# Attention layers over sorted edges: four pre-activation banks, one bank for the masked maxima in two rounds, sums nine groups behind

## The edit

Tile t's pre-activation lies in bank t mod 4 (before: t mod 3). The masked logits of a batch use bank 4 alone, for two groups in each of two rounds (before: banks 3 and 4 in one step). The steps of a batch, by c mod 4, are now:

| work of a batch | before | after |
|---|---|---|
| TensorE, masked logits | both halves at 1 | first half at 1, second at 2 |
| VectorE, maxima over the mask | both at 2 | first at 2, second at 3 |
| VectorE, running maxima | 2 | 3 |
| TensorE, maxima at the edges | 2 | 3 |
| VectorE, exponents (two small operations) | 3 | 0 of the next batch, ahead of its finished logits |
| ScalarE, rescaling factors / weights | 2 / 3 | 3 / 0 of the next batch |

The weighted sums, their weights and the merges come nine groups behind the pre-activations in place of eight.

```diff
-LAG = 8
+LAG = 9
...
-STEPS_IN_BODY = 47
+STEPS_IN_BODY = 44
...
-                    if c % BAT == 2 and c >= BAT and b <= BATCHES:
+                    if c % BAT == 3 and c >= BAT and b <= BATCHES:
...
-                    if c % BAT == 3 and c >= BAT and b <= BATCHES:
-                        w, neg = Wt[:, span(i, 2 * SLOTS, UN * (b - 1), UN)], Wn[:, span(i, 2 * SLOTS, UN * (b - 1), UN)]
-                        act.wait_ge(s_we, lin(i, per, at))
+                    if c % BAT == 0 and c >= 2 * BAT and b - 1 <= BATCHES:
+                        w, neg = Wt[:, span(i, 2 * SLOTS, UN * (b - 2), UN)], Wn[:, span(i, 2 * SLOTS, UN * (b - 2), UN)]
+                        act.wait_ge(s_we, lin(i, per, at - 1))
...
                     for j in range(2):
                         t = 2 * c + j
-                        u, b = t % (2 * SLOTS), bank(t % 3)
-                        if t >= 3:
-                            if t % 4 == 2:
-                                pe.wait_ge(s_st, lin(i, 2 * SLOTS, COLS * k + NT + t - 3))
+                        u, b = t % (2 * SLOTS), bank(t % 4)
+                        if t >= 4:
+                            if t % 4 == 3:
+                                pe.wait_ge(s_st, lin(i, 2 * SLOTS, COLS * k + NT + t - 4))
                             else:
-                                pe.wait_ge(s_zd, lin(i, 2 * SLOTS * 3 // 4, ADDS * k + NT + (t - 3) // 4 * 3 + (t - 3) % 4 + 1))
+                                pe.wait_ge(s_zd, lin(i, 2 * SLOTS * 3 // 4, ADDS * k + NT + t // 4 * 3 + t % 4 - 2))
...
-                def masked_logits(i, b):
-                    for m in range(2):
-                        to = bank(3 + m)
...
+                def masked_logits(i, b, m):
+                    to = bank(4)
+                    if m:
+                        pe.wait_ge(s_mr, lin(i, SLOTS // BAT, BATCHES * k + b + 1))
+                    mmul(to, bigid, onehots(i, UN * b + 4 * m, 4), start=True, stop=False)
+                    mmul(to, negbig, onesb.unsqueeze(1).to_broadcast([P, 4, P]), start=False, stop=False)
+                    if m == 0:
+                        pe.wait_ge(s_ltc, lin(i, SLOTS // BAT, BATCHES * k + b + 1))
...
+                    last.then_inc(s_mx, 1)
...
@@ -968,8 +970,10 @@
                         if c % BAT == 0:
                             transposed_logits(i, b)
                         if c % BAT == 1:
-                            masked_logits(i, b)
+                            masked_logits(i, b, 0)
                         if c % BAT == 2:
+                            masked_logits(i, b, 1)
+                        if c % BAT == 3:
                             maxima_at_edges(i, b)
...
-                        v.tensor_tensor(zr[:, j ^ (c // 2 % 2), :], bank((2 * c + j) % 3), ring[u][:, 0:D], ALU.add).then_inc(s_zd, 1)
+                        v.tensor_tensor(zr[:, j ^ (c // 2 % 2), :], bank((2 * c + j) % 4), ring[u][:, 0:D], ALU.add).then_inc(s_zd, 1)
...
-                        logit(1, bank((2 * c + 1) % 3))
+                        logit(1, bank((2 * c + 1) % 4))
...
+                def maxima(i, b, m):
+
+                    dve.wait_ge(s_mx, lin(i, 2 * SLOTS // BAT, 2 * (BATCHES * k + b) + m + 1))
+                    return v.tensor_reduce(Ms[:, span(i, SLOTS, BAT * b + 2 * m, 2)], bank(4).rearrange("p (s t) -> p s t", s=2), AX.X, ALU.max)
+
                 def running_maxima(i, b):
 
                     at, at1 = span(i, SLOTS, BAT * b, BAT), span(i, SLOTS, BAT * b + 1, BAT)
-                    for m in range(2):
-                        dve.wait_ge(s_mx, lin(i, 2 * SLOTS // BAT, 2 * (BATCHES * k + b) + m + 1))
-                        do(v.tensor_reduce(Ms[:, span(i, SLOTS, BAT * b + 2 * m, 2)], bank(3 + m).rearrange("p (s t) -> p s t", s=2), AX.X, ALU.max))
-                    settle()
+                    do(maxima(i, b, 1))
+                    settle()
+                    dve.wait_ge(s_mr, lin(i, SLOTS // BAT, BATCHES * k + b + 1))
                     do(v.tensor_tensor(Ms[:, at], Ms[:, at], Lf[:, at], ALU.max))
...
                 def step(i, c):
                     b = c // BAT - 1
+                    if c % BAT == 0 and 1 <= b <= BATCHES:
+                        exponents(i, b - 1)
                     if 0 <= b < BATCHES:
                         if c % BAT == 0:
                             finished_logits(i, b)
                         if c % BAT == 2:
+                            maxima(i, b, 0).then_inc(s_mr, 1)
+                        if c % BAT == 3:
                             running_maxima(i, b)
-                        if c % BAT == 3:
-                            exponents(i, b)
                     if c < NSUP:
                         logits(i, c)
                     if c >= LAG:
```

More of the change, by code:

```diff
@@ L387, in build @@
         s_ae = sem("s_ae")
+        s_mr = sem("s_mr")
         s_as = sem("s_as")
@@ L734, in step @@
                                        ACT.Exp).then_inc(s_ax, 1)
-                    if c % BAT == 3 and c >= BAT and b <= BATCHES:
-                        w, neg = Wt[:, span(i, 2 * SLOTS, UN * (b - 1), UN)], Wn[:, span(i, 2 * SLOTS, UN * (b - 1), UN)]
-                        act.wait_ge(s_we, lin(i, per, at))
+                    if c % BAT == 0 and c >= 2 * BAT and b - 1 <= BATCHES:
+                        w, neg = Wt[:, span(i, 2 * SLOTS, UN * (b - 2), UN)], Wn[:, span(i, 2 * SLOTS, UN * (b - 2), UN)]
+                        act.wait_ge(s_we, lin(i, per, at - 1))
                         act.sem_inc(s_apass, 1)
                         act.activation(w, w, ACT.Relu).then_inc(s_ex, 1)
-                        act.wait_ge(s_ex, lin(i, 3 * per, 3 * at - 2))
+                        act.wait_ge(s_ex, lin(i, 3 * per, 3 * at - 5))
                         act.sem_inc(s_apass, 1)
                         act.activation(w, w, ACT.Exp, scale=-1.0).then_inc(s_ex, 1)
-                        act.wait_ge(s_ex, lin(i, 3 * per, 3 * at - 1))
+                        act.wait_ge(s_ex, lin(i, 3 * per, 3 * at - 4))
                         act.sem_inc(s_apass, 1)
                         act.activation(neg, w, ACT.Copy, scale=-1.0).then_inc(s_ex, 1)
-                        act.wait_ge(s_ex, lin(i, 3 * per, 3 * at))
+                        act.wait_ge(s_ex, lin(i, 3 * per, 3 * at - 3))
                     sup = c + 1 - LAG
@@ L928, in transposed_logits @@
                     mmul(bank(7, P)[0:3 * GT, :], lp, identb, start=True, stop=True).then_inc(s_lt, 1)
-                def masked_logits(i, b):
-                    for m in range(2):
-                        to = bank(3 + m)
[L933 to L941, removed]
+                def masked_logits(i, b, m):
[6 more added lines that the diff above has]
+                        pe.wait_ge(s_ltc, lin(i, SLOTS // BAT, BATCHES * k + b + 1))
+                    for j in range(4):
+                        col = SEL0 + 4 * m + j
+                        last = mmul(to[:, j * P:j * P + P], cb[0:3 * GT, col:col + 1].to_broadcast([3 * GT, P]), lpT[0:3 * GT, :],
+                                    start=False, stop=(j == 3))
+                    last.then_inc(s_mx, 1)
                 def maxima_at_edges(i, b):
```

## The program it belongs to

```python
for k in range(3):
    xl = x @ Wl[k] + bl[k]
    xr = x @ Wr[k] + br[k]
    ef = ea2 @ We[k]
    m = leaky_relu(xl[src2] + xr[dst2] + ef, 0.2)
    logit = m @ att[k]
    alpha = segment_softmax(logit, dst2)
    out = segment_sum(xl[src2] * alpha[:, None], dst2) + b_out[k]
    ...
```

## Where the time went without the edit

| what | value |
|---|---|
| time, median of 3 runs (lowest to highest) | 4358.33 us (4358.09 to 4359.63) |
| the profiled execution, its own time and its span | 4357.12 us, 4355.3 us |
| mean granted TensorE clock | 0.91 |
| PE busy | 3427.7 us (79%) |
| DVE busy | 2324.2 us (53%) |
| ACT busy | 1076.8 us (25%) |
| POOL busy | 874.0 us (20%) |
| PE, DVE, ACT, POOL busy in 820 to 880 us | 56.65, 49.88, 21.12, 26.62 us of 60 |

### One profiled run, no edit

The page is one execution under the profiler, slowest core; times in us unless marked ns, Lnnn a source line. Parts: engine busy times, 40 slices in busy tenths (PEclk is TensorE's granted clock), DMA queues, the critical chain, the costliest instruction groups (busy, mean ns, idle before and its releaser), DMA issues.

```text
span 4355.3 us, 53647 instructions
## 1 busy us (share of the span) xinstructions
PE 3427.7 (79%) x14083; PEld 2085.1 (48%) x14084; DVE 2324.2 (53%) x5733; ACT 1076.8 (25%) x2495; POOL 874.0 (20%) x919
## 2 busy tenths in 40 slices
PE   5106669997799977999829999997829992998998
PEld 2003335554355543555517777775416641664344
DVE  6116688886788876888741111111566526662233
ACT  0005513332033330333301111110316501661000
POOL 5760034441244412444220000001000000000000
PEclk9559989998899988999959999998969996998899
DMA  2010044441344422444245445452130102000000
GB/s 72 2 32 0 0 130 108 113 108 43 90 111 110 108 68 70 114 107 112 70 146 201 172 165 182 155 188 82 51 134 1 45 0 92 1 27 22 16 32 33
DMA packets 125808, 361.02 MB, mean 83 GB/s; under 512 B 18833, under 2 KB 23672, under 8 KB 124857
## 3 DMA queue, kind: packets, MB, share of 16 engines
q0 software_dynamic: 52320, 154.20, 13.6%
q1 hardware_dynamic: 73161, 201.62, 13.1%
q10 hardware_dynamic: 144, 3.28, 0.2%
HBM read 326.83 MB, written 32.03 MB: 82 GB/s over the span
## 4 chain that ended last, share of the span: by engine, by line
PE 39%; DVE 10%; issue 6%; ACT 2%; DMA 1%; POOL 1%; DVEq 0%; POOLq 0%; SPq 0%; ACTq 0%; PEldq 0%
PE PS L1096 11%; PE PS L1106 5%; PE PS L1153 5%; PE PS L1190 3%; PE PS L1197 3%; PE PS L957 3%; DVE RO L1739 2%; PE PS L919 2%; ACT RB L865 2%; PE PS L1163 2%; DVE RB L1764 1%; DVE RO L1726 1%; DVE RO L1758 1%; PE PS L923 1%; PE PS L920 1%
## 5 line engine op out<-in xcount | busy, mean ns | idle before, releaser
L651 POOL DMA_INDIRECT XRT<-xl_d,idxr x423 | 436.3, 1031 | 477.9 <-PE PS L957 378.9
L919 PE MATMUL PS<-XRT,RO 128*128 x1584 | 443.4, 390 | 44.7 <-issue 34.9
L1153 PE MATMUL PS<-RA,RB 128*128 128x257 f32 x1600 | 400.0, 395 | 60.7 <-DVE RB L1764 56.4
L957 PE MATMUL PS<-XRT,RW 128*128 128x257 f32 x1692 | 407.5, 382 | 23.3 <-DVE RA L1443 19.4
L957 PEld LDWEIGHTS PS<-XRT,RW 128*128 128x128 f32 x1692 | 317.4, 190 | 138.0 <-issue 64.7
L1153 PEld LDWEIGHTS PS<-RA,RB 128*128 128x128 f32 x1600 | 288.2, 191 | 172.2 <-DVE RB L1764 99.7
L1690 DVE TENSOR_TENSOR RA<-XRT,PS 128x256 f32<-128x256 f32 x136 | 57.3, 421 | 457.3 <-ACT XRT L818 457.3
L1371 DVE SCALAR_TENSOR_TENSOR RW<-RW,RB 128x512 f32<-128x512 f32 x396 | 261.7, 686 | 0.0
L1096 PE MATMUL PS<-XRT,RW 128*128 128x256 f32 x1152 | 251.7, 381 | 1.3 <-ACT XRT L812 1.3
L1443 DVE SCALAR_TENSOR_TENSOR RA<-RA,RW,PS 128x514 f32 x264 | 198.0, 750 | 98.3 <-PE PS L957 84.1
L919 PEld LDWEIGHTS PS<-XRT,RO 128*128 (+1 forms) x1584 | 147.8, 99 | 203.6 <-issue 63.6
(11 more groups left out here) (315 smaller groups left out, 4976.3 us busy)
## 6 DMA issues: line engine op xcount, KB each, us to landing
XRT<-in_L_ffn_w_down SPq DMA_DIRECT2D x17, 2048.0 KB, 9.2
RW<-in_L_ffn_w_gate SPq DMA_DIRECT2D x9, 2048.0 KB, 9.6
RW<-in_L_ffn_w_up SPq DMA_DIRECT2D x9, 2048.0 KB, 14.7
RA<-in_L_ffn_w_gate SPq DMA_DIRECT2D x8, 2048.0 KB, 9.9
RA<-in_L_ffn_w_up SPq DMA_DIRECT2D x8, 2048.0 KB, 14.6
XRT<-m_d SPq DMA_DIRECT2D x16, 640.0 KB, 8.9
y_d<-RB SPq DMA_DIRECT2D x17, 512.0 KB, 9.6
RW<-in_L_ffn_W SPq DMA_DIRECT2D x16, 512.0 KB, 4.7
```

Of the source, the lines that this page charges most:

```text
L651: pool.indirect_dma_start(ring[u % (2 * SLOTS)], None, table, bass.IndirectOffsetOnAxis(ap=index, axis=0)).then_inc(s_g[c % SLOTS], 16)
L919: mmul(b, onehots(i, t, 1), xr3f[:, bass.ds(n * (3 * D) + part * D, D)], start=(part == 0), stop=False)
L957: last = mmul(bank(5 + half, HS), wring[:, t % 4, :], ring[t % (2 * SLOTS)][:, HS * half:HS * half + HS], start=(j == 0), stop=(j == 1))
L1153: last = mmul(bank(4 * (g % 2) + j, C + 1), wts[c % 3][:, j * P:j * P + P], hx4[:, s, h, :], start=(s == 0), stop=(s == NT - 1))
```

## Timing with the edit

The kernel now needs 0.61% more time.

The changed kernel took 4383.87 us (median of 5 runs, 4383.49 to 4387.8) against 4358.33 us in the same series: a ratio of 1.0061, with a 95% interval of 1.0046 to 1.0075. It is slower by 25.5 us. The profiled execution took 4387.8 us, the longest of the five.

The account below looks back on a forecast made before the run. The prediction took TensorE's stream to bound the steady part. From 4358 us it added 11 us (7 for exponents at back edges, 4 for layer tails) and took off 8 us for small gaps: 4361 us, range 4332 to 4378 us.

Parts of the forecast that it names:

- What bounds the kernel: TensorE's stream: Steady part of a pass: TensorE's stream of columns bounds; a weighted sum's eight matmuls take 1.74 us, VectorE mostly waits for TensorE.
- A fourth bank and the mask in halves buy little.: Steady part: letting TensorE run ahead and VectorE start sooner takes no matmul away, so both buy little.
- The small gains: Small gaps of TensorE that a fourth bank and the spread mask may close, put at 8 us.
- rival way: Mutual-wait gaps, some 0.4 us in each of 66 batches, close; exponents' delay hidden: 4336 us; over 0.2% faster has chance 0.35.
- Some 0.4 us, 18 times, make at most 7 us more: Loop's back edge: exponents ahead of the logits TensorE awaits add some 0.4 us, over six passes and three layers.
- In the other batches the delay was covered: Batches away from the back edge: TensorE's own work should cover the exponents' 0.4 us.
- One more sum in the tail, one less in the steady part: 1.3 us for each layer, 4 us.: Layer ends, nine groups behind: one more sum at 3.02 us, one less at 1.74 us in the steady part.

## Review

### Why the prediction was wrong

The forecast was 4361 us, no change that counts. Measured were 4383.87 us, 25.5 us more than the 4358.33 us of before, and outside the forecast's upper bound of 4378 us.

The main cause is TensorE's idle at the back edge of the loop of 12 steps. The change put VectorE's exponents ahead of the finished logits that TensorE waits for, and the running maxima into the step before. The idle grew from 1.45 to 1.67 us to 2.44 us and more, and TensorE's clock then fell to half far more often, behind the same back edges: 24 stretches of 3.4 us in place of 8, at about 1.4 us each. With the exponents put behind the finished logits again (in a kernel with three banks) the time fell from 4381.93 to 4360.53 us; with the idle filled by eight matmuls whose results nobody uses, it fell from 4383.87 to 4361.46 us.

- **What bounds the kernel: TensorE's stream. Right.** No engine got more work, and every microsecond lost was one in which TensorE stood or ran at half clock.
- **"A fourth bank and the mask in halves buy little." Right for the bank, low for the rest.** Going back to three banks gave 4381.93 us, so the bank brings nothing measurable. The small gains were put at 8 us and were about 18 us: less its wait, and less 1.4 us for each half-clock stretch, a loop pass takes 56.2 us on average before and 55.0 us in the changed kernel, and there are 15 such passes. Some 12 us of it is one gap of TensorE of 0.8 us that stood behind the maxima at the edges in the batch after each back edge. This gap is gone in the changed kernel, also with three banks, but is still there in the kernel before with only the exponents and the lag changed. So it went with the mask in two rounds and the later steps that this brings; the two weren't tried apart. The 18 us lie between the forecast's 8 us and the 26 us of its rival way, in which small gaps close and the exponents stay hidden; that they stay hidden was wrong.
- **"Some 0.4 us, 18 times, make at most 7 us more": the first term that was mis-sized.** There are 15 back edges, and the waits grew by 43.5 - 22.6 = 20.9 us: 9.5 us at the ten of the first two layers and 11.4 us at the five of the third. The exponents took 0.56 us, not 0.4, as a small operation's start-to-start distance is more than its 0.17 us. VectorE came 0.44 us later to the merge, because the running maxima (1.0 us of wait in all) had moved into that step; the forecast looked only at what was moved ahead of the logits, and not at what was moved ahead of the merge. And in the third layer VectorE stood 1.06 to 1.91 us more inside the finished logits. The kernel before has no such second pause. In the other batches the delay was covered, as forecast, but for the second batch of each layer, where TensorE now waits 1.0 us.
- **The clock had no term at all: the step that failed.** 24 stretches of 3.4 us at half clock stood behind the back edges in place of 8. At 1.4 us each the 16 more are 22 us; the eight added matmuls took 21 of the 24 away and gave back 27.6 us of clock. The trace of before would have shown the price: eight loop passes with a stretch at 1.2 GHz in them took 59.1 us on average, and seven with as long a wait and none took 57.7 us.
- **"One more sum in the tail, one less in the steady part: 1.3 us for each layer, 4 us." Nearly right.** The tail grew by 2.2 us in each layer, 6.5 us, with an unchanged 3.02 us from sum to sum. What a layer has outside the 15 loop passes and the tail, where the missing sum would show, got 3.3 us shorter in all. The two make 3.2 us.

The gap of 0.8 us, once, in the second layer of the kernel before (L946 brings the maxima to the edges, L919 is the next pre-activation):

```profile
1342.36 0.34 PE L946 MATMUL PS<-RW,RO 128*128 128x3 bf16 x8
1343.53 0.81 PE L919 MATMUL PS<-XRT,RO 128*128 x3 [0.83 <-issue]
```

The sum: 21 us of waits and 22 us of clock, less 18 us given back, make 25 us, and 25.0 us were measured over the loop passes. With the 3.3 us less in the rest of the layers, 6.5 us in the tails and 2.5 us outside the three passes over the edges, whose cause wasn't looked for, this is the 30.7 us by which the profiled execution's span is longer. The clock and the given-back term depend on each other and are known to some 3 us, as a stretch costs 1.3 to 1.6 us.

The Trainium skill, TensorE: Matmul & The Clock Gate, part 1, says that the throttled state is the default one and that activity releases the throttle. The traces agree: the granted clock was 0.51 for 6.8 us behind an idle of 2.50 us, and 1.00 at a back edge whose idle the eight matmuls had cut to 0.71 us.

What stays open: VectorE's second pause in the third layer. It is in the changed kernel and in all of its three variants, and not in the two kernels whose mask is done in one step. It stands each time after the eighth operation behind the back edge and lasts 1.06 to 1.91 us. In all 20 cases it ends 1.72 to 1.89 us after a packet of the instruction queue starts, however long it is. So it looks like a wait for instructions that depends on where the code lies and not on what the operation does; no run moved the code alone. It also isn't shown what decides whether the clock falls behind a wait of about 2 us: with the exponents behind the finished logits, waits of 1.68 to 2.09 us had a half-clock stretch behind them in 12 of 15 cases, and in the kernel before with only the exponents and the lag changed, waits of 1.98 to 2.14 us had one in 3 of 10.

### What to carry to other kernels

Before an operation is moved to make slack, look at which wait of the bounding engine it comes ahead of, at the loop's back edge above all, where one engine's pause is already another's idle. Price an added idle of TensorE twice: its own length, and the work behind it at half clock, here about 1.4 us for each 3.4 us stretch. Where such an idle can't be removed, matmuls that nobody needs can be cheaper than the idle (here 22.4 us gained), but they cost where TensorE wouldn't have waited (here 5.2 us). And when the body of a loop changes, look in the trace for pauses of an engine that nothing releases: the same pause cost TensorE up to 1.8 us a pass when it fell ahead of its operand, and nothing at that wait when it fell just behind it.

### What the runs showed of the hardware

The granted clock fell more often behind longer idles, but the length of the idle didn't decide it alone. Waits of 0.71 to 1.11 us at a back edge (with eight matmuls more) had no half-clock stretch behind them in 10 cases of 10. Waits of 1.45 to 1.67 us (before) had one of 3.4 us in 8 of 15. Waits of 2.44 to 2.50 us (the changed kernel's first two layers) had one of 3.4 or 6.8 us in 9 of 10, and waits of 3.31 to 4.26 us one of 6.8 us in 5 of 5. Between them the order isn't strict: waits of 1.68 to 2.09 us had one in 12 of 15 (exponents behind the finished logits), and waits of 1.98 to 2.14 us in 3 of 10 (the kernel before with the exponents ahead and the lag of nine). During a half-clock stretch the engine goes on computing: the matmuls at 1.2 GHz follow one another at half speed, 13 records in 6.8 us against 26.

VectorE stands for 2.33 to 2.73 us at the back edge of its loop, in every kernel here, and no semaphore ends the pause. At all 90 back edges of the six traces an 8 KB packet of the instruction queue (q14) starts 0.33 to 0.67 us after VectorE has stopped, and VectorE goes on 1.97 to 2.25 us after that. The Trainium skill, Runtime: NRT & Kernel Launch, section on instruction fetch mechanics, says that a taken branch to a target outside the sequencer's fetched window makes it fetch before it can go on. The place of the pause and these packets agree with this. That it is the cause isn't shown by an experiment, and the trace doesn't say for which engine a packet is.
